# An experts' stage written into the programs of the cross-attention stage before it

**Trace summary.** How to read it: one execution, slowest core, us unless ns; L and a number is a source line. 1 busy time by engine, 2 the same in 40 slices (tenths; PEclk the granted TensorE clock), 3 DMA queues, 4 the chain that set the end, 5 groups by cost and what they waited for, 6 DMA issues and landing times. The chain is left out here.

```text
span 2189.0 us, 44024 instructions
## 1 busy us (share of the span) xinstructions
PE 2010.7 (92%) x15930; PEld 791.0 (36%) x15930; DVE 1727.3 (79%) x3041; ACT 1392.0 (64%) x2573; POOL 1500.6 (69%) x712
## 2 busy tenths in 40 slices
PE   6899999999999999999999999999999999599998
PEld 4532323233323233333332323233323232276766
DVE  5857878787888787878888878888878887388876
ACT  2307676767676767676767676767777767344443
POOL 0108888888888888888889888888888989300000
PEclk7859999999999999999999999999999999799999
DMA  3312322323232323222223232323232210200000
GB/s 97 102 39 76 78 81 70 85 66 90 63 91 65 89 73 80 76 79 74 77 72 80 69 82 68 82 67 83 67 85 64 69 33 7 58 16 19 11 10 10
DMA packets 112370, 142.33 MB, mean 65 GB/s; under 512 B 19102, under 2 KB 89072, under 8 KB 112160
## 3 DMA queue, kind: packets, MB, share of 16 engines
q1 hardware_dynamic: 81242, 74.75, 14.3%
q10 hardware_dynamic: 30278, 62.73, 9.8%
q0 software_dynamic: 640, 2.10, 0.2%
HBM read 76.75 MB, written 6.29 MB: 38 GB/s over the span
## 5 line engine op out<-in xcount | busy, mean ns | idle before, releaser
L573 POOL TENSOR_TENSOR x_weights<-x_weights,x_gate_T 128x1024 f32<-128x1024 f32 x576 | 1350.6, 2370 | 319.4 <-ACT x_weights L752 318.7
L802 DVE TENSOR_REDUCE x_top<-x_ps_r 128x2 f32<-128x800 f32 (+1 forms) x1024 | 994.4, 988 | 295.4 <-PE x_ps_r L1047 284.5
L752 ACT ACTIVATE x_weights<-x_ps_s 128x512 f32<-128x512 f32 x1664 | 903.7, 596 | 428.6 <-PE x_ps_s L1063 419.9
L1080 PE MATMUL x_ps_o<-x_weights,x_values 128*32 128x512 f32 x6656 | 886.6, 605 | 22.1 <-ACT x_o_sb L668 21.8
L1047 PE MATMUL x_ps_r<-x_k_aug,x_q_aug 57*128 57x400 bf16 (+1 forms) x2048 | 362.0, 338 | 4.0 <-DMA x_k_aug<-x_row_bf 2.5
L1063 PE MATMUL x_ps_s<-x_q_aug,x_k_aug 60*128 60x256 bf16 x3328 | 326.0, 274 | 23.4 <-ACT x_weights L752 9.7
L1063 PEld LDWEIGHTS x_ps_s<-x_q_aug,x_k_aug 60*128 60x128 bf16 x3328 | 110.4, 95 | 592.0 <-ACT x_weights L752 421.5
L1017 DVE TENSOR_TENSOR x_weights<-x_weights,x_ps_g 128x1024 f32<-128x1024 f32 x256 | 309.9, 1210 | 16.6 <-ACT x_weights L752 16.6
L1080 PEld LDWEIGHTS x_ps_o<-x_weights,x_values 128*32 128x32 f32 x6656 | 133.1, 108 | 209.6 <-issue 134.5
L1401 POOL DMA_DIRECT2D out_dram<-moe_res x8 | 6.2, 773 | 293.7 <-DVE moe_res L1622 293.7
L1476 ACT ACTIVATE moe_hT<-moe_ps_h,moe_b 128x512 f32<-128x512 f32 x128 | 87.8, 686 | 140.2 <-PE moe_ps_h L1409 140.2
(11 more groups left out here) (181 smaller groups left out, 1469.9 us busy)
## 6 DMA issues: line engine op xcount, KB each, us to landing
x_k_aug<-x_k_part SPq DMA_DIRECT2D x896, 52.0 KB
x_nat<-in_mask_BxSxS_ik_dram ACTq DMA_DIRECT2D x16, 1601.0 KB, 8.9
x_nat<-in_fside_BxSxS_dram ACTq DMA_DIRECT2D x16, 1601.0 KB, 9.7
x_ctx_nat<-in_ctx_dram SPq DMA_DIRECT2D x16, 768.0 KB
x_q_aug<-x_q_part SPq DMA_DIRECT2D x224, 32.0 KB
x_q_aug<-x_top_part SPq DMA_DIRECT2D x192, 2.0 KB
x_dram<-x_weights ACTq DMA_DIRECT2D x8, 256.0 KB, 2.3
x_x_q<-x_dram SPq DMA_DIRECT2D x16, 128.0 KB, 2.2
```

Source lines behind the costliest of these rows:

```text
L573: pool.tensor_tensor(w[:, :, 0:SQ], w[:, :, SQ:], gate_T[:, t, :].unsqueeze(1).to_broadcast([P, HG, SQ]), ALU.mult)\
L752: act.activation(w[:, 2 * e:2 * e + 2, SQ:], ps_s[e][:, :].rearrange("p (h q) -> p h q", h=2), ACT.Exp).then_inc(exp_ready, 1)
L802: dve.tensor_reduce(top4[:, :, :].rearrange("p (e i) h -> p e i h", e=2)[:, :, j * QT + qt, part], bank_pair(m)[:, :, 0:PART[part]], AX_X, ...
L1080: last = pe.matmul(ps_o[32 * j:32 * j + 32, :], values[u][:, t, (DH + 1) * h:(DH + 1) * h + 32], ring(u, g, t)[:, place, :], start=(t == 0 ...
```

**Old kernel.**

| | us |
|---|---|
| median of 3 runs (lowest to highest) | 2192.81 (2189.29 to 2195.22) |
| profiled execution, its own time | 2190.65 |
| its span in the trace | 2189.0 |
| TensorE busy / VectorE / ScalarE / GpSimd | 2010.7 / 1727.3 / 1392.0 / 1500.6 |
| one expert job in the steady stretch: period on TensorE | 1.75 |
| in it: hidden layer (TensorE), ReLU (ScalarE), second layer (TensorE) | 1.02, 0.69, 1.05 |
| granted TensorE clock, 1870 to 1880 us, 1880 to 1890, 1890 to 1900, 1900 to 1920 | 1.00, 0.63, 0.50, 0.84 |

**Computes.**

```python
# cross-attention, 16 heads of 8
logits = jnp.einsum('bhqd,bhkd->bhqk', q, k) / jnp.sqrt(jnp.asarray(dh, q.dtype))
logits = logits + neg[:, None, :, :]
attn = jax.nn.softmax(logits, axis=-1)
attn = attn * group_prob[:, None, :, :]
...
x = _layernorm(x + _L0_xattn_ref(...))
# experts: n = 4096 rows, D = 128, H = 128, E = 15, K = 3
shared = jax.nn.relu(xt @ sW1 + sb1) @ sW2 + sb2
probs = jax.nn.softmax((xt @ router_W + router_b) / T, axis=-1)
top_p, top_i = jax.lax.top_k(probs, K)
cw = cw.at[jnp.arange(n)[:, None], top_i].set(top_p)
h = jax.nn.relu(jnp.einsum('nd,edh->neh', xt, eW1) + eb1)
ye = jnp.einsum('neh,ehd->ned', h, eW2) + eb2
x = _layernorm(x + shared + jnp.einsum('ned,ne->nd', ye, cw))
```

**Modification.** The second pass is gone as a pass: its loads and computations are written into the engines' programs of the first, with the SBUF and PSUM of buffers that the last batch no longer needs, and no barrier lies between the two. In the last batch the sync engine loads the experts' weights and the first two chunks; VectorE and ScalarE normalise the first chunk in group 2 (slots 1 to 4), TensorE turns it, and it is routed in group 3. The last batch's closing jobs (its last sums, the turn, the output projection, the residual, the store) are done between the first chunk's expert jobs; their PSUM is the bank of the sums. The functions that compute an expert job are as before but for names. The core of the diff:

```diff
+    if last:
+        jobs.update({(2, 5): "b1", (2, 9): "x2T"})
...
+    if last:
+        jobs[3, 0] = "route"
...
+        in_neg = carver(neg[OTHER][:, :, :].rearrange("p t k -> p (t k)").bitcast(F32))
+        in_values = carver(values[OTHER][:, :, :].rearrange("p t v -> p (t v)"))
+        in_q = carver(q_aug[OTHER][:, :, :].rearrange("p h q -> p (h q)").bitcast(F32))
+        w1, w2 = in_keys(JOBS, MH), in_keys(JOBS, D)
+        res = [in_keys(TT, D), in_q(TT, D)]
...
+        tied = in_values(TT * E, E).rearrange("p (t i) j -> p t i j", t=TT)
+        x2T = [in_values(CH) for _ in range(2)]
...
+            def load_experts():
+                sp.wait_ge(d_read, side_number[B - 2]["v3"] + 1)
+                sp.wait_ge(k_split, 2 * B)
+                for g in range(G):
+                    sp.wait_ge(k_loaded[g], B * K_STEP)
+                for dst, src in ((b1_rows[0:E, :], eb1), (b1_rows[E:JOBS, :], sb1.rearrange("(a h) -> a h", a=1)), (b2, eb2),
+                                 (b2_shared, row_bcast(sb2)), (w_router, router_W), (b_router, row_bcast(router_b))):
+                    sp.dma_start(dst, src).then_inc(small_loaded, 16)
+                for dst, src in ((w1[:, 0:E, :], eW1.rearrange("e d h -> d e h")), (w1[:, E, :], sW1),
+                                 (w2[:, 0:E, :], eW2.rearrange("e h d -> h e d")), (w2[:, E, :], sW2)):
+                    sp.dma_start(dst, src).then_inc(we_loaded, 16)
+
+            def load_y(c):
+                if c < 2:
+                    sp.wait_ge(f_read, front_number[B - 1]["f6"] + 1)
+                else:
+                    sp.wait_ge(yin_free, c - 1)
+                sp.wait_ge(y2_stored, 16 * (c * CH // SQ + CH // SQ))
+                sp.dma_start(yin[c % 2], y2_c[c]).then_inc(y_loaded[c % 2], 16)
...
+                if is_last:
+                    load_experts()
...
+                if is_last:
+                    load_y(0)
+                    load_y(1)
...
                     if is_last:
+                        if (g, t) == (2, 3):
+                            root_x2(0)
+                        if (g, t) == (3, 2):
+                            exponent(0)
...
+            def root_x2(c):
+                act.wait_ge(var1_ready, c + 1)
+                act.activation(std1[:, :], mv1[:, :, 1], ACT.Sqrt, bias=eps2[:, :]).then_inc(std1_ready, 1)
...
+            def experts(c, u, prepare, first=False):
+                for e in range(JOBS):
+                    relu(c * JOBS + e, e)
+                    if first and e == 2:
+                        copy_job(FRONT_END, "turn", B, 0)
+                    if first and e == 8:
...
+            def all_experts():
                 copy_sums(B * SLOTS - 1 + LAG, side_number[B - 1]["sum2"])
-                copy_job(FRONT_END, "turn", B, 0)
-                store(B - 1)
-                act.wait_ge(y2_stored, 16 * B)
+                act.wait_ge(exp_ready, 2 * B * SLOTS + 2)
+                act.wait_ge(f_read, front_number[B - 1]["x2T"] + 1)
+                act.sem_inc(h_copied, 2)
+                act.sem_inc(o_ready, 2)
+                experts(0, 0, True, first=True)
+                with act.Fori(0, PAIRS) as i:
...
+                        if name == "route":
+                            first_logits(J)
+                    if is_last and (g, t) == (2, 1):
+                        variance(0, 0, 0)
+                    if is_last and (g, t) == (2, 4):
+                        dve.wait_ge(small_loaded, 16 * 6)
+                        dve.wait_ge(set_up, 3)
+                        normalize(0, 0, 0)
+                    if is_last and g == 3 and 4 <= t < 10:
+                        weigh(0, 0, 0, t - 4)
...
+            def first_logits(J):
+                dve.wait_ge(d_ready, J + 1)
+                dve.tensor_tensor(logit[:, :, :], bank("d", J)[:, 0:TT * E].rearrange("p (t e) -> p t e", t=TT),
+                                  b_router[:, :].unsqueeze(1).to_broadcast([P, TT, E]), ALU.add).then_inc(d_read, 1)
+                dve.wait_ge(d_read, J + 1)
+                dve.sem_inc(step, 1)
+                peaks(0, 0)
...
+            def experts(c, u, prepare, first=False):
+
+                ahead = c * PREP + PREP
+                dve.wait_ge(cw_ready, c + 1)
...
+                    last.then_inc(o_read, 1)
+                    if first and e == 1:
+                        scale(SIDE_END, B * G - 1, G - 1)
+                    if first and e == 5:
+                        residual(SIDE_END + 1, B - 1)
+                    if e == 0 and not first:
+                        variance_sum(c - 1, 1 - u)
...
+            def all_experts():
+                dve.wait_ge(f_read, FRONT_END)
+                dve.wait_ge(m_read, B * G * STEPS)
+                dve.wait_ge(d_read, SIDE_END)
+                dve.sem_inc(o_read, 2)
+                experts(0, 0, True, first=True)
...
+            def experts(c, u, prepare, first=False):
+                for e in range(JOBS):
+                    if e + 1 < JOBS:
+                        hidden(c * JOBS + (e + 1), e + 1, u)
+                    elif prepare:
+                        hidden(c * JOBS + JOBS, 0, 1 - u)
+                    second(c * JOBS + e, e, u)
+                    if first and e == 0:
+                        job(SIDE_END, "sum3", None, None, B * G - 1)
+                    if first and e == 2:
+                        job(FRONT_END, "turn", None, None, SIDE_END)
+                    if first and e == 4:
+                        job(SIDE_END + 1, "out", None, None, FRONT_END)
+                    if e == 3:
+                        turn_cw(c, u)
...
+            def all_experts():
+                pe.wait_ge(we_loaded, 16 * 4)
+                hidden(0, 0, 0)
+                experts(0, 0, True, first=True)
+                with pe.Fori(0, PAIRS) as i:
+                    for u in range(2):
+                        experts(i * 2 + (1 + u), 1 - u, True)
+                experts(CHUNKS - 1, 1, False)
+
             def epilogue():
                 for back in range(LAG):
                     apply(B - 1, G - 1, KT - LAG + back, B * SLOTS - LAG + back, (B - 1) % 2)
-                job(SIDE_END, "sum3", None, None, B * G - 1)
-                job(FRONT_END, "turn", None, None, SIDE_END)
-                job(SIDE_END + 1, "out", None, None, FRONT_END)
...
-def experts_pass(nc, y2_dram, router_W, router_b, sW1, sb1, sW2, sb2, eW1, eb1, eW2, eb2, out):
...
-        x2T = [s.sb(f"x2T{u}", [P, CH]) for u in range(2)]
-        cw = [s.sb(f"cw{u}", [P, TT, E]) for u in range(2)]
...
-    experts_pass(nc, x2_dram, *[a["L0_ffn_" + n] for n in ("router_W", "router_b", "sW1", "sb1", "sW2", "sb2",
-                                                           "eW1", "eb1", "eW2", "eb2")], out)
```

More of the change, by code:

```diff
@@ L214, in cross_pass, with carver, carve @@
         ones_row = k_part[2][0:3, :]
[L217 to L224, removed]
+        def carver(flat):
+            taken = [0]
+            def carve(*shape, rows=P):
+                at = taken[0]
+                taken[0] += math.prod(shape)
+                part = flat[0:rows, at:taken[0]]
+                return part if len(shape) == 1 else part.rearrange("p (a b) -> p a b", a=shape[0])
+            return carve
+        carve = carver(arena[:, :, :, :].rearrange("p r h q -> p (r h q)"))
         wav_w, wav_wT = carve(3, P), carve(3, P)
@@ L287, in cross_pass @@
         passed = s.sem("passed")
+        we_loaded, small_loaded = s.sem("we_loaded"), s.sem("small_loaded")
+        y_loaded = [s.sem(f"y_loaded{u}") for u in range(2)]
+        set_up, yin_free = s.sem("set_up"), s.sem("yin_free")
+        step, fin_step = s.sem("step"), s.sem("fin_step")
+        var1_ready, std1_ready, x2_ready = s.sem("var1_ready"), s.sem("std1_ready"), s.sem("x2_ready")
+        x2T_ready, x2T_copied = s.sem("x2T_ready"), s.sem("x2T_copied")
+        router_ready, shifted_ready, expd_ready = s.sem("router_ready"), s.sem("shifted_ready"), s.sem("expd_ready")
+        cw_ready, cwT_ready, cwT_copied = s.sem("cw_ready"), s.sem("cwT_ready"), s.sem("cwT_copied")
+        h_ready, h_copied = s.sem("h_ready"), s.sem("h_copied")
+        o_ready, o_read = s.sem("o_ready"), s.sem("o_read")
+        var2_ready, std2_ready = s.sem("var2_ready"), s.sem("std2_ready")
+        above_ready, rank_ready = s.sem("above_ready"), s.sem("rank_ready")
+        res_ready, res_free = s.sem("res_ready"), s.sem("res_free")
+        out_stored = [s.sem(f"out_stored{u}") for u in range(2)]
         N_SET = 12
@@ L387, in wait_free @@
         def wait_free(pe, kind, number):
[L389 removed]
+            for kind, number in freed_at.get((kind, number), ()):
                 pe.wait_ge({"m": m_read, "f": f_read, "d": d_read}[kind], number + 1)
@@ L518, in _ @@
             cycles(cycle)
+            for c in range(2, CHUNKS):
+                load_y(c)
         @block.gpsimd
@@ L528, in _ @@
             pool.memset(eps, EPS).then_inc(made, 1)
```

(216 more changed lines are left out.)

371 lines of the change are left out of this document (59 added, 312 removed).

**Outcome.** The edit hardly moved the run time (-0.37%).

The changed kernel takes 2183.84 us (median of 16 runs, 2174.30 to 2193.47) against 2192.47 for the kernel before (16 runs, 2186.14 to 2197.73): a ratio of 0.9963, 95% interval 0.9947 to 0.9978. It is faster, by about 8.6 us, less than half of what was forecast, and outside the forecast's range of 2166 to 2181.

A forecast was written before the change was run, and what follows sets the result against it. It took a serial stretch after the last value sums, not any engine's throughput, as the bound; 28.7 - 4.5 - 5 gave about 19 to 20 us less, 2173 us, range 2166 to 2181.

The forecast's parts named there:

- strongest doubt: Groups 2 and 3: 2 MB of weights and table loads delay maxima and scores, chunk 0 waits stack; 20 us back.
- The closed gap: After the last value sums: first accumulation some 3 us later, near 1881 us, 28.7 us earlier than before.
- What chunk 0 gives back: First accumulation of chunk 0 to that of chunk 1: 36 us instead of 31.5, minus 4.5.
- head start: Chunk 0: TensorE had run ahead while routing was awaited, so 31.5 us against 33.3 for the next chunk; now lost.
- the price of the longer last batch: Last batch: statistics and normalisation about 2 us, two table loads 1.28 us each, turn and routing a little TensorE; 5 us.

**Why the gain was less than half of the forecast.**

The forecast had three terms: 28.7 us won by closing the gap between the last value sums and the first accumulation, 4.5 given back in the first chunk, and 5 given back in a longer last batch, in all 19 to 20 us less. The medians differ by 8.6.

**Main cause: VectorE's routing steps waited for GpSimd.** In the last batch GpSimd multiplies weights by the gate without a pause, reading both from SBUF, in products of 2.37 us. The first chunk's routing was put beside it. Three of its four wide groups of steps that read two inputs from SBUF took 14.23 us instead of 3.48; a product of 0.3 us waited each time for GpSimd's product to end and took 2.2 on average. The fourth started between two products and took 1.10, as before. VectorE's own gate products stand behind them in its order. TensorE waited 5.47 us for one of them, and a few slots earlier 1.55 us for ScalarE, which itself had waited 1.34 us for another. From the split of the last maxima, a step of VectorE ahead of the last group, to the end of the last value sums the kernel took 45.24 us instead of 34.34, 10.9 more. With one operand of each step moved to PSUM, the same steps in the same slots took 1.10, 1.08 and 1.29 us, that stretch 35.35, and the kernel 2169.02 us, 0.9897 of the kernel before. With the routing moved behind the last slot, where GpSimd is nearly done, the stretch took 35.22 and the kernel 2173.15 us. The loads of the experts' weights, which the forecast named as its strongest doubt, stood in both runs as in the changed kernel, so they are not what lengthened that stretch.

The Trainium skill, on the page "SBUF — State Buffer", section "Who interferes with whom", says that a VectorE instruction with two SBUF inputs contends with a GpSimd instruction that reads SBUF, since its second input comes through a read interface that the two engines share. The same page of the Trainium skill, section "SBUF: two separate sides", says that whichever of the two starts first holds it for its whole instruction and the other is blocked. This case's traces agree: 2.2 us for a step of 0.3 beside products of 2.37, a product of 3.24 us behind a wide step, and no delay of either with one input in PSUM.

**The closed gap came out as sized, in part by luck.** The forecast took the first accumulation to come 3 us after the last value sums instead of 31.8. It came after 3.40: 28.4 us won against 28.7 forecast. But in the run with one operand in PSUM, where TensorE does not stand still just before, it came after 7.08 us, since the first hidden layer was issued 2.46 us late and its matmuls then ran at a lower clock (0.83 in the window from 1890 to 1900 us). The forecast had no term for that late issue, and its cause stays open.

**What chunk 0 gives back came out near, in part by luck.** Forecast were 36 us instead of 31.5 from the first accumulation of chunk 0 to that of chunk 1, 4.5 more, for the head start that TensorE no longer has and for the closing jobs between the expert jobs. From the first accumulation to the end of the kernel it took 283.75 us instead of 279.32: 4.4 more. Chunk 0 itself gave back less: 34.96 us (1899.85 to 1934.81), 3.5 more, and 33.92 in each of the three experiments, 2.4 more. In the changed kernel the clock fell to 0.62 around the end of that chunk, with TensorE at work throughout; the rest of the 4.4 lies in later chunks. VectorE's first accumulation of chunk 1, and the window with the lower clock:

```profile
1934.81 1.13 DVE L1302 SCALAR_TENSOR_TENSOR x_nat<-x_ps_r,x_nat 128x128 f32<-128x128 f32 x4 [1.19 <-PE x_ps_r L1619]
...
1931.50:1936.00 4.50, 4.50 (x15) 2.92 (x14) 3.10 (x8) 0.69 (x1) 0.00 (x0) 0.62 0.01 4
```

**The step that failed is the price of the longer last batch.** Forecast were 5 us for norm, table loads, turn and routing matmuls together; measured were 16.5, namely 5.6 in group 2, from a gate product to the split of the last maxima (18.33 instead of 12.78), and 10.9 after it. The forecast counted the norm's steps and the table loads, which group 2 about bears out in size. Of the routing it counted only a little time of TensorE; VectorE's routing steps it put at nothing, without a reason, and GpSimd beside them it did not mention. At the prices that these steps have with GpSimd idle, nothing would have been nearly right: with one operand in PSUM the stretch is 35.35 us, 1.0 more than in the kernel before. So 9.9 of the 10.9 us are VectorE's waits for GpSimd with all that hung on them, and the last 1.0 was not taken apart. In all, 28.4 - 4.4 - 5.6 - 10.9 leaves 7.5 us, near the 8.6 of the medians.

**In group 2 the sum was near, its reason was not the table loads alone.** VectorE's steps of the norm are 3.2 us there, where the forecast counted about 2. With the square root's table loads taken out (and the square root with them), the stretch was 19.90 us instead of 18.33: GpSimd then worked without a pause and the normalisation took 3.05 us instead of 1.12. It looks as if one wait had hidden the other; this rests on one run. Of the 5.6 us, 2.2 go with the clock: the same code took 16.11 us where the granted clock was 1.00 and 18.33 where it was 0.81. How the other 3.3 divide between the norm's steps and the loads stays open.

**The clock added to it.** From 1870 to 1900 us TensorE's granted clock was 0.77 to 0.88 over three windows of 10 us, a mix of its levels of 2.4 and 1.2 GHz. Behind the stop of 1.55 us the same 8 matmuls of the value sums took 1.93 us instead of 1.07, and behind the stop of 5.47 us the last 40 took 7.10 instead of 4.71 in the kernel before. With the PSUM operands the clock was 1.00 from 1870 to 1890 us. But not every stop has a slow stretch behind it: in the run without the square root 8 such matmuls took 1.07 us behind a stop of 1.53.

**What to carry to other kernels.**

Work moved beside another engine must be priced beside it and not by its time alone: look at which of its steps read two operands from SBUF, and at whether GpSimd reads SBUF at that time. Short steps suffered most here, since each waited for an instruction of the other engine to end. Before hiding such steps, put one operand into PSUM, or leave them in the open where GpSimd is idle: here the routing done in the open, after the last slot, was cheaper than the same work hidden.

**What had not been expected of the hardware.**

VectorE's wait is per instruction: four products of 128 x 225, 0.3 us each, took 8.81 us beside GpSimd, and 1.29 both with GpSimd idle and with one operand in PSUM beside a busy GpSimd. GpSimd waits as well: one of its products behind a wide step of VectorE took 3.24 us instead of 2.37, and none over 2.39 with the operand in PSUM. A normalisation step with one tensor input and two columns as scalars, from SBUF to SBUF, was held up as well (3.05 us for four instead of 1.12), in the run without the square root, while the reductions from PSUM beside GpSimd were not (0.98 to 0.99 us). The Trainium skill, on the page "SBUF — State Buffer", section "Who interferes with whom", counts such a step among those that can take the shared ports in a faster mode; which mode it ran in, no trace here shows.
